# Head of a fused attention and scan kernel: image turned in quarters, drift products and input loads reordered, keys ahead of queries, early table load

### What is the reference?

```python
x = x + local_attention(gn(x))   # 8 heads of 32; each pixel attends to its 3 x 3 window; the keys and
                                 # values also get the two offsets (dx, dy) of the window place
x = x + scans(gn(x))             # h = h @ A + Bv * x_t along columns, rows and both diagonals;
                                 # y = Cv * h + (Dv + res) * x_t; the four results are summed
```

### What was edited?

The first image is turned in four jobs of two transposes in place of two jobs of four, each into a bank of its own, with statistics and a copy for each; G1 takes another bank (v_ps). The identity is now issued by ScalarE's queue, ahead of the first half of the image, and so are the two loads of wo behind it; SyncE begins with the second half of the image, and loads the rows for the drift products ahead of the weights. ScalarE does a first exponential on a blank element before the drains. The drift products go between G1 and the first keys, all three, in op_ps. Both key products of part 0 go ahead of the queries of strip 0. Normalisation of image 0 is in three parts, the last behind VectorE's drain of keys. The second window copy moves from slot 0 to slot 1, and the second value product from slot 1 to slot 0. GpSimd's later memsets move ahead of the first inverse root.

```diff
-    WIN_SLOTS = [-1, 0, 3, 7, 8, 10]
-    V_SLOTS = [0, 1, 1, 2, 4, 5, 7, 8, 9, 10, 11, 12]
+    WIN_SLOTS = [-1, 1, 3, 7, 8, 10]
+    V_SLOTS = [0, 0, 1, 2, 4, 5, 7, 8, 9, 10, 11, 12]
...
+    XT_JOBS = [4, 2]
...
-        NORM_ROWS = [(0, 2 * BR + 1), (2 * BR + 1, H)]
+        NORM_ROWS = [[(0, BR + 1), (BR + 1, 3 * BR + 1), (3 * BR + 1, H)], [(0, 2 * BR + 1), (2 * BR + 1, H)]]
+        def parts_to(i, row):
+            return (len(NORM_ROWS[0]) if i else 0) + next(n + 1 for n, (_, r1) in enumerate(NORM_ROWS[i]) if min(row, H) <= r1)
...
+        BANK_OF = {("XT", 0, 1): score_banks[0], ("XT", 0, 2): score_banks[1], ("XT", 0, 3): qt_ps, ("G1", 0): v_ps, ...
...
         def _(sp):
-            sp.dma_start(ident, ins["constants"][:, 0:P]).then_inc(norm_in, 16)
             half = slice(NJ // 2 * C, NJ * C)
             sp.dma_start(by_token[:, 0, half], x_v[0][:, half]).then_inc(x_halves[1], 16)
-            sp.dma_start(weights[:, :, :].rearrange("c k n -> c (k n)"), ins["weights"]).then_inc(weights_in, 16)
-            sp.dma_start(xp[C:CA, 0, :], ins["pos_k"]).then_inc(pos_in[0], 16)
             for r in range(2):
                 sp.dma_start(wv_rows[:, P * r:P * r + P]...
-            sp.dma_start(pos, ins["rows"][:, heads * depth:]).then_inc(drift_in, 16)
-            for hg in range(2):
-                sp.dma_start(wo[2 * depth * hg:2 * depth * (hg + 1)], ...
+            sp.dma_start(weights[:, :, :].rearrange("c k n -> c (k n)"), ins["weights"]).then_inc(weights_in, 16)
+            sp.dma_start(xp[C:CA, 0, :], ins["pos_k"]).then_inc(pos_in[0], 16)
+            sp.dma_start(pos, ins["rows"][:, heads * depth:]).then_inc(lines_in, 16)
...
+            def drift_sources():
+                pe.wait_ge(drift_in, DRIFT_IN)
+                for g in range(2):
+                    done = nc.tensor.transpose(op_ps[:, 2 * g:2 * g + 2], wv_rows[:, P * g:P * g + P], ident[0:2, 0:2])
+                done.then_inc(drift_done, 1)
+            def drift_product():
+                pe.wait_ge(drift_made, 1)
+                for g in range(2):
+                    done = nc.tensor.matmul(op_ps[0:2, P:P + C], wv_pos[:, g, :], wo[:, g, :], start=(g == 0), stop=(g == 1))
+                done.then_inc(drift_done, 1)
+            def drift_lines():
+                pe.wait_ge(drift_made, 2)
+                pe.wait_ge(lines_in, 16)
+                nc.tensor.matmul(op_ps[0:C, 2 * P:2 * P + W + H], drift[:, :], pos[:, :], start=True, stop=True).then_inc(drift_done, 1)
...
             keep_busy(4, pt_ps)
+            pe.wait_ge(members_made, 1)
+            pe.wait_ge(stats1_done, XT_JOBS[0])
+            run_job(("G1", 0))
+            drift_sources()
+            keep_busy(2, pt_ps)
+            drift_product()
+            keep_busy(2, pt_ps)
+            drift_lines()
             pe.wait_ge(act_drained, drains_to(("XT", 0, 0)))
-            pe.wait_ge(members_made, 1)
-            pe.wait_ge(stats1_done, 2)
-            run_job(("G1", 0))
-            keep_busy(4, pt_ps)
...
             run_job(("K", 0, 0, 0))
+            run_job(("K", 0, 0, 1))
             queries(0)
-            run_job(("K", 0, 0, 1))
-            pe.wait_ge(drift_made, 2)
-            nc.tensor.matmul(op_ps[0:C, 0:W + H], drift[:, :], pos[:, :], start=True, stop=True).then_inc(drift_done, 1)
...
+            act.dma_start(ident, ins["constants"][:, 0:P]).then_inc(norm_in, 16)
             act.dma_start(by_token[:, 0, half], x_v[0][:, half]).then_inc(x_halves[0], 16)
+            for hg in range(2):
+                act.dma_start(wo[2 * depth * hg:2 * depth * (hg + 1)], ...
+            act.wait_ge(blank_zeroed, 1)
+            nc.scalar.activation(first_exp[:, :], blank[:, 0:1], ACT.Exp)
...
             normalize(0, 0)
             normalize(0, 1)
             dve.wait_ge(parity_made, 1)
             drain_keys(("K", 0, 0, 1))
+            normalize(0, 2)
...
             nc.gpsimd.memset(xp[0:C, 0, :], 0.0).then_inc(borders_zeroed, 1)
+            nc.gpsimd.memset(xp[0:C, 1, :], 0.0).then_inc(borders_zeroed, 1)
+            nc.gpsimd.memset(v_tok[:, :, :, :, :, depth:DS], 1.0).then_inc(ones_made, 1)
+            nc.gpsimd.memset(v_sb[:, :, :, :, :, :], 0.0).then_inc(values_zeroed, 1)
             pool.wait_ge(pads_zeroed, PADS)
             pool.wait_ge(guarded1, 1)
             inverse_root(gn1, rstd1)
-            nc.gpsimd.memset(xp[0:C, 1, :], 0.0).then_inc(borders_zeroed, 1)
-            nc.gpsimd.memset(v_tok[:, :, :, :, :, depth:DS], 1.0).then_inc(ones_made, 1)
-            nc.gpsimd.memset(v_sb[:, :, :, :, :, :], 0.0).then_inc(values_zeroed, 1)
```

More of the change, by code:

```diff
@@ L105, in conv_attention_scan @@
     PLACES = ("early", "mid", "late", "end")
-    JOBS = {(-1, n): job for n, job in enumerate([("XT", 0, 0), ("XT", 0, 1), ("G1", 0), ("K", 0, 0, 0), ("K", 0, 0, 1)])}
+    XT_JOBS = [4, 2]
+    JOBS = {(-1, n): job for n, job in enumerate([("XT", 0, u) for u in range(XT_JOBS[0])] + [("G1", 0), ("K", 0, 0, 0), ("K", 0, 0, 1)])}
     JOBS |= {(0, "early"): ("K", 0, 1, 0), (0, "mid"): ("K", 0, 1, 1), (1, "mid"): ("K", 0, 2, 0), (2, "early"): ("K", 0, 2, 1),
@@ L164, in conv_attention_scan @@
         k_bd = sb("k_bd", [P, 2, 2, 2, HP * WP])
-        stats1 = sb("stats1", [C, 2, 6])
+        stats1 = sb("stats1", [C, XT_JOBS[0], 6])
         gn1 = sb("gn1", [C, 4])
@@ L185, in conv_attention_scan @@
         blank = sb("blank", [P, P])
+        first_exp = sb("first_exp", [P, 1])
         minus_half = sb("minus_half", [C, 1])
@@ L239, in proj_bank @@
             return v_ps[0:C, 0:QC] if s in (LAST - 2, LAST) else op_ps[0:C, 3 * QC:4 * QC]
-        NORM_ROWS = [(0, 2 * BR + 1), (2 * BR + 1, H)]
-        BANK_OF = {("XT", 0, 1): score_banks[0], ("K", 0, 0, 1): pt_ps, ("K", 0, 1, 1): scan_ps} | {("K", 1, part, 1): scan_ps for part in range(len(K_ROWS[1]))}
+        NORM_ROWS = [[(0, BR + 1), (BR + 1, 3 * BR + 1), (3 * BR + 1, H)], [(0, 2 * BR + 1), (2 * BR + 1, H)]]
+        def parts_to(i, row):
+            return (len(NORM_ROWS[0]) if i else 0) + next(n + 1 for n, (_, r1) in enumerate(NORM_ROWS[i]) if min(row, H) <= r1)
+        BANK_OF = {("XT", 0, 1): score_banks[0], ("XT", 0, 2): score_banks[1], ("XT", 0, 3): qt_ps, ("G1", 0): v_ps, ("K", 0, 0, 1): pt_ps, ("K", 0, 1, 1): scan_ps} | {("K", 1, part, 1): scan_ps for part in range(len(K_ROWS[1]))}
         masked, scored, maxed, shifted, exped, recipd = (sem(n) for n in ("masked", "scored", "maxed", "shifted", "exped", "recipd"))
@@ L288, in conv_attention_scan @@
         blank_zeroed = sem("blank_zeroed")
-        DRIFT_IN, SCAN_IN = 80, 32
+        DRIFT_IN, SCAN_IN = 64, 32
+        lines_in = sem("lines_in")
         drift_done, drift_made, lines_made, fixed_made = (sem(n) for n in ("drift_done", "drift_made", "lines_made", "fixed_made"))
@@ L408, in _ @@
                     .then_inc(drift_in, 16)
-            sp.dma_start(pos, ins["rows"][:, heads * depth:]).then_inc(drift_in, 16)
-            for hg in range(2):
-                sp.dma_start(wo[2 * depth * hg:2 * depth * (hg + 1)], ins["wo"].rearrange("(r n) (g c) -> n g r c", r=2, g=2)[:, hg]).then_inc(drift_in, 16)
+            sp.dma_start(weights[:, :, :].rearrange("c k n -> c (k n)"), ins["weights"]).then_inc(weights_in, 16)
+            sp.dma_start(xp[C:CA, 0, :], ins["pos_k"]).then_inc(pos_in[0], 16)
+            sp.dma_start(pos, ins["rows"][:, heads * depth:]).then_inc(lines_in, 16)
             sp.dma_start(fixed_in[:, P:], ins["constants"][:, P:]).then_inc(mask_in, 16)
@@ L462, in queries @@
                 after(pe, ot_ready, s - 3)
-                pe.wait_ge(xp_ready, 2 * i + (1 if n < 2 else 2))
+                pe.wait_ge(xp_ready, parts_to(i, BR * (n + 1)))
                 src = xp_img[i][:, 1 + BR * n:1 + BR * n + BR, 1:W + 1].rearrange("p r (b c) -> p r b c", c=BC)
@@ L541, in run_job @@
                     i, u = job[1:]
-                    for j in range(NJ // 2):
-                        jj = u * (NJ // 2) + j
+                    n = NJ // XT_JOBS[i]
+                    for j in range(n):
+                        jj = u * n + j
                         done = nc.tensor.transpose(bank[0:C, P * j:P * j + P], by_token[:, i, C * jj:C * jj + C], ident)
@@ L548, in run_job @@
                 else:
-                    done = group_statistics(bank, stats1 if job[0] == "G1" else stats2[:, job[1]])
+                    done = group_statistics(bank, stats1[:, 0:XT_JOBS[job[1]]] if job[0] == "G1" else stats2[:, job[1]])
                 done.then_inc(job_done, 1)
@@ L565, in job_slot @@
                 elif job[0] == "G1":
-                    pe.wait_ge(stats1_done, 2 * (i + 1))
+                    pe.wait_ge(stats1_done, sum(XT_JOBS[:i + 1]))
                 elif job[0] == "G2":
@@ L569, in job_slot @@
                 elif job[0] == "K":
-                    pe.wait_ge(xp_ready, 2 * i + 2)
+                    pe.wait_ge(xp_ready, parts_to(i, sum(K_ROWS[i][job[2]]) - 1))
                 run_job(job)
@@ L620, in _ @@
```

(54 more changed lines are left out.)

### What did one profiled run look like?

One profiled execution on the slowest core, in us unless ns is written; L12 is line 12 of the kernel. 1 busy time (PEld: TensorE's weight loads), 2 busy tenths in 40 slices (PEclk: granted clock), 3 DMA queues, 4 the chain that ended last, 5 costly groups with the idle time before them and its releaser, 6 DMA issues.

```text
span 112.2 us, 3985 instructions; the slowest of 8 cores (111.4 to 112.2 us)
## 1 busy us (share of the span) xinstructions
PE 103.1 (92%) x1613; PEld 84.0 (75%) x1613; DVE 71.9 (64%) x181; ACT 64.8 (58%) x133; POOL 44.6 (40%) x53
## 2 busy tenths in 40 slices
PE   6989999699999979999989999899988999899970
PEld 6978667488788867868967888576966888679960
DVE  0345562456679678666664858887656878966860
ACT  0072978549745636778467668737454326693951
POOL 7008689702030547320312157230323007568840
PEclk9999999999999999999999999999999999999998
DMA  2754000531530025000530044230300000000033
GB/s 70 179 102 132 0 6 2 141 101 44 147 89 10 3 75 138 4 6 0 132 94 21 21 107 121 63 75 21 90 6 0 9 3 0 0 0 9 0 140 140
DMA packets 10164, 6.45 MB, mean 58 GB/s; under 512 B 1337, under 2 KB 9913, under 8 KB 10146
## 3 DMA queue, kind: packets, MB, share of 16 engines
q1 hardware_dynamic: 10002, 6.00, 20.1%
q10 hardware_dynamic: 144, 0.20, 0.6%
HBM read 1.36 MB, written 0.79 MB: 19 GB/s over the span
## 4 chain that ended last, share of the span: by engine, by line
PE 65%; ACT 8%; DVE 6%; DMA 6%; SPq 5%; issue 5%; DVEq 2%; POOL 1%; ACTq 0%
PE v_ps L478 7%; PE op_ps L502 7%; PE qt_ps L467 6%; DMA v_sb<-v_tok 6%; SPq L426 5%; PE score_ps L457 5%; PE pt_ps L615 5%; PE job_ps L547 5%; PE scan_ps L601 4%; PE pt_ps L489 4%; PE score_ps L601 4%; PE op_ps L526 4%; ACT state L792 3%; PE qt_ps L601 2%; PE scan_ps L547 2%
## 5 line engine op out<-in xcount | busy, mean ns | idle before, releaser
L1139 POOL TENSOR_TENSOR probs<-probs,mx 128x480 f32<-128x480 f32 (+1 forms) x17 | 16.0, 943 | 45.1 <-DVE mx L906 45.0
L900 DVE TENSOR_TENSOR probs<-score_ps,fixed_in 128x480 f32<-128x480 f32 (+1 forms) x17 | 10.6, 624 | 9.4 <-PE score_ps L457 9.4
L748 ACT ACTIVATE v_tok<-v_ps 120x512 f32<-120x512 f32 (+1 forms) x12 | 7.2, 599 | 9.7 <-PE v_ps L478 7.1
L478 PE MATMUL v_ps<-weights,xw 99*120 99x256 f32 (+1 forms) x48 | 12.5, 384 | 0.1
L739 ACT ACTIVATE q_sb<-qt_ps 128x256 f32<-128x256 f32 x16 | 6.2, 386 | 10.4 <-PE qt_ps L467 10.3
L502 PE MATMUL op_ps<-v_sb,pt_sb 128*32 128x66 f32 x480 | 10.1, 223 | 1.6 <-issue 1.0
L502 PEld LDWEIGHTS op_ps<-v_sb,pt_sb 128*32 128x32 f32 x480 | 7.7, 108 | 4.9 <-issue 4.2
L467 PE MATMUL qt_ps<-xp,weights 99*128 99x128 f32 x64 | 11.0, 294 | 0.0
L906 DVE TENSOR_REDUCE mx<-probs 128x8 f32<-128x480 f32 (+1 forms) x17 | 10.6, 622 | 0.5
L734 ACT ACTIVATE probs<-probs 128x480 f32<-128x480 f32 (+1 forms) x17 | 9.8, 577 | 1.8 <-POOL probs L1139 1.8
L457 PE MATMUL score_ps<-k_bd,q_sb 64*32 64x120 f32 x512 | 10.6, 270 | 0.1
(11 more groups left out here) (138 smaller groups left out, 211.6 us busy)
## 6 DMA issues: line engine op xcount, KB each, us to landing
v_sb<-v_tok SPq DMA_DIRECT2D x24, 123.8 KB, 2.6
out<-by_token SPq DMA_DIRECT2D x4, 192.0 KB, 1.9
v_sb<-v_tok SPq DMA_DIRECT2D x8, 82.5 KB
by_token<-in_x SPq DMA_DIRECT2D x1, 384.0 KB, 4.5
v_sb<-v_tok SPq DMA_DIRECT2D x8, 41.2 KB
weights<-in_weights SPq DMA_DIRECT2D x1, 297.0 KB
by_token<-in_x ACTq DMA_DIRECT2D x1, 192.0 KB, 3.0
by_token<-in_x SPq DMA_DIRECT2D x1, 192.0 KB, 3.6
```

Source lines behind the costliest of these rows:

```text
L478: done = nc.tensor.matmul(dst, xw[:, g % 2, 2 * pair + t, 0:KC * (r1 - r0)], wv.rearrange("c (j e d) -> c e j d", e=2, d=depth), start=Tru ...
L900: nc.vector.tensor_tensor(by_bank(probs[:, s % 2, heads_of(g), 0:NK], g), scores_of(g), by_bank(mask[:, heads_of(g)], g), ALU.add)\
L1139: nc.gpsimd.tensor_tensor(scores, scores, mx[:, s % 2, heads_of(g)].unsqueeze(2).broadcast_to(list(scores.shape)), ALU.subtract)\
```

### How long did it take before?

| what | value |
|---|---|
| time, median of 3 runs | 113.7 us (113.61 to 114.11) |
| the profiled execution's own time | 113.71 us |
| its span on the slowest core (core 1) | 112.2 us; all cores 111.4 to 112.2 |
| granted TensorE clock, cores | 0.993 to 1.0 of full speed |
| TensorE busy (matmul) | 103.1 us, 92% of the span |
| VectorE busy | 71.9 us, 64% |
| ScalarE busy | 64.8 us, 58% |
| GpSimd busy | 44.6 us, 40% |
| head, until the first scores begin | 12.20 us |

### What did the forecast say?

The prediction took TensorE, busy for 92% of the span, as the limit, so earlier starts would last: 0.35 us (scores) plus 0.85 us (mainly values) makes 1.2 us gained. It forecast 112.5 us, 80% range 111.6 to 113.6.

### Did it help?

New time over old: 1.0358, so slower.

| what | before | after |
|---|---|---|
| time, median of 4 runs | 113.81 us (113.61 to 114.11) | 119.28 us (117.64 to 121.06) |
| ratio after to before | | 1.0358, 95% interval 1.0321 to 1.0394 |
| the profiled execution's own time | 113.71 us | 118.21 us |
| its span on the slowest core | 112.2 us (core 1) | 116.3 us (core 2) |

The change made the kernel slower by 3.6%.

The account below looks back on a forecast made before the run.

Parts of the forecast that it names:

- TensorE is the limit: Through most of the kernel: TensorE is busy for 92% of the span, and the chain after the head runs almost wholly through it.
- time won early lasts to the end: Before the first strips: time saved there should last to the end, so the gain is a sum of start times.
- the forecast sum: Whole kernel: 0.35 us from earlier scores plus 0.85 us, the larger piece being values, gives 1.2 us gained.
- the scores: After keys and queries: scores start only some 0.35 us earlier than 12.20, since queries stand behind one more product.
- the values: First strip: with both value products there, loads start about 1.4 us earlier and the 0.96 us wait before weighted sums nearly vanishes.
- The statistics product: Head: left at 7.3 us, give or take 0.3, as all eight transposes start about 0.5 us later, partly made up by quarters.
- the key product: Head, after normalisation: should start near 10.0 us instead of 10.48, 0.45 us gained.
- among the padding: Head: drift products, formerly ahead of the keys with filler, go among the padding, helping keys start near 10.0 us.
- the worst case of the prediction: Head and first strip: late image half delays the statistics product 0.8 us, heavier first strip delays loads again; time 113.8 us.
- The range: Whole kernel's time: 80% range 111.6 to 113.6 us around 112.5; slower by over 0.5% given 0.08.

### Why was the prediction wrong?

The main cause of the measured loss of 3.6%: in the changed kernel TensorE stood idle for up to 2.2 us behind the statistics product, waiting for the output projection's rows (wo), and after that its granted clock was half for some 10 us (11 to 21 us) on some of the cores. In the profiled execution cores 2 and 4 had a mean clock of 0.956 and spans of 116.3 and 115.6 us, the other six 0.994 to 1.0 and at most 112.1. Core 5 gives the price: its drift products began at 9.17 us and those of core 2 at 9.25, both when wo had landed (after waits of 1.64 and 2.21 us), but core 5 kept its clock and needed 112.1 us, core 2 116.3. That is 4.2 us, which is the whole distance of the slowest core from before (116.3 less 112.2 is 4.1 us). Core 5's row:

```profile
9.17 0.28 PE L620 MATMUL op_ps<-fixed_in,rows_in 2*128 2x2 f32 x2 [1.64 <-DMA wo<-in_wo]
```

Three runs show it from both sides. With eight filler products (products of a blank tile) put into the gap and the loads issued as before, the clock held on all cores and the time fell from 119.3 to 115.8 us. With the second image's load held back until wo had landed, the wait shrank to 0.86 us at most and the kernel took 0.9943 (0.9908 to 0.9978) of the time before. And in the kernel before, with wo made late, taking away four fillers that cost no time made it go from 115.6 to 120.9 us, with all eight cores of the profiled execution at 0.926 to 0.956. The clock is not all of the loss: with the fillers in the gap the time was still 1.0142 of that before. The fillers stand ahead of the keys there, and in the profiled execution the slowest core (113.7 us) had its image late; how much is due to which was not tried.

Why wo came late: its loads moved to ScalarE's queue, SyncE's list became shorter, and so the load of the second image was issued at 4.3 to 4.5 us instead of 6.4 to 6.7, into the time in which wo was moving. Held back, that load no longer made TensorE wait for more than 0.86 us; and with the wo loads alone put back on SyncE's queue, which also puts the image's load later (5.8 to 6.1 us), the kernel took 0.9938 (0.9893 to 0.9982) of the time before. On core 2, ScalarE's queue (q10) moved its last packets between 7.6 and 7.8 us (queue: packets, MB, share of the 16 engines):

```profile
q1 hardware_dynamic: 19, 0.03, 58.6%
q10 hardware_dynamic: 12, 0.00, 9.9%
```

TensorE was released only at about 9.2 us, and between 7.8 and 9.2 only SyncE's queue (q1) moved anything:

```profile
q1 hardware_dynamic: 87, 0.13, 31.3%
```

The Trainium skill, "DMA: Bandwidth & Descriptors", section "Queues, rings and completion order", says that a DMA engine's increment of the semaphore lands only after all earlier writes of that DMA engine, those of its other queues included. The 1.4 us (7.8 to 9.2) fit this, and so does the kernel with the load held back, where wo was there at 6.8 to 8.3 us on the eight cores, against 7.8 to 9.2; which part of the delay was packets and which was the increment was not tried.

Point by point:

- That TensorE is the limit and that time won early lasts to the end was right. On the cores that kept their clock the changed kernel had spans of 110.5 to 111.0 us in the best four, and with the second image's load held back the median of a die was 110.5 and 110.6, against 112.0 and 111.6 before. That is 1.0 to 1.5 us, and the forecast sum, for the scores and the values together, was 1.2.
- The statistics product was forecast at 7.3 us, give or take 0.3, because the transposes would start 0.5 us later. They did (core 1: weight load at 4.51 instead of 3.99), but the product began at 6.4 to 7.1: the image turned in quarters, the bank of its own and the early table together more than made up for it. Which of them did is not shown.
- The step that failed is the next: that the key product would start near 10.0 us because the drift products go "among the padding". It took for granted that their loads had landed. Before, TensorE came to the drift products at 8.6 to 9.2 us, behind its fillers, and did not wait; now it came to them at 7.0 to 7.8 us, and wo was there at 7.8 to 9.2. On the eight cores the keys began at 10.0 to 11.8 us, and on a core with its full clock (core 1) the scores at 12.48 us, 0.28 later than before where 0.35 earlier was forecast. Only on core 3, which did not visibly wait, did the keys begin at 10.02 as forecast, and the scores there at 11.89. With the second image's load held back the scores began at 11.55 to 12.44: on four cores 0.35 to 0.65 us earlier than on the same core before, on the other four between 0.11 earlier and 0.56 later, so that the forecast size came on half of the cores.
- The larger failure is in what idle time was taken to cost. The fillers were read as nothing but filler, whose place is free. They held the clock, and the worst case of the prediction, a head late by 0.8 us and 113.8 us in all, priced a delay at its length and had no term for the clock. The wait of 2.2 us on core 2 cost 4.2 us on top of the delay.
- The values were forecast rightly: with both value products in the first strip the loads should start about 1.4 us earlier and the wait of 0.96 us before the first weighted sum nearly vanish. In the changed kernel, on a core with its full clock, the loads were issued only 0.80 us earlier (17.15 instead of 17.95), as the scores were late, but 4.67 us after the scores where it had been 5.75. The wait was gone, and the weighted sum began at 20.91 instead of 21.72. With the second image's load held back the loads started 0.5 to 1.7 us earlier than on the same core before.
- The range counted on a typical core. The time is that of the slowest of eight: with the second image's load held back the median core of a die gained 1.0 to 1.5 us, but the time only 0.6% (0.9943, as above), about 0.65 us.

What stays open: why a gap of the same size lowers the clock on one core and not on another, and why the image comes later on single cores in some executions of the new load order (the statistics product at 8.6 us on one core, with 6.3 to 7.4 on the others, in the run with eight fillers; at 8.9 and 9.0 on two cores, with 6.5 to 7.6 on the others, in the run with the wo loads back on SyncE's queue).

### What carries over to other kernels?

Before moving filler products or what stands behind them, ask which load the engine will then meet first and when it lands; a gap of TensorE costs its length and then, if the clock falls, 10 us or more at half speed behind it. Shortening one queue's list moves the later transfers on it forward, and these can hold up a small load that someone now waits for. On several cores, look at all of them: in the profiled execution the change made four of the eight faster (110.5 to 111.0 us), and two slow ones set the time.

### What did the runs show of the hardware that was not expected?

The clock fell at short waits: 2.21 and 1.70 us on two cores of the changed kernel, and on core 0 of the kernel before, with wo loaded late and the four fillers taken out, at this one:

```profile
9.51 0.26 PE L632 MATMUL op_ps<-fixed_in,rows_in 2*128 2x2 f32 x1 [1.28 <-DMA wo<-in_wo]
```

But it held after 1.64 us on core 5 of the changed kernel, and after 1.69 us on core 5 of the kernel before with wo loaded late and the fillers kept. The length of the wait alone does not decide. On core 2 of the changed kernel the clock was still 1.00 from 9 to 10 us and 0.96 from 10 to 11, so it fell some 1.7 us after the wait had ended. Nor did the clock come back quickly with work: there it was 0.50 from 11 to 20 us while TensorE was busy for 8.53 of the 9 us (3.53 and 5.00), and on core 1 of the kernel before with late wo and no fillers it was still 0.50 there although TensorE was busy for all of it, and 0.50 up to 26 us.
